# The modulation stage of a two-layer kernel spread over the stages behind it

## The chip, the cores and the metric

The program runs on one core of a Trainium2 chip. The metric is the device time of one execution in microseconds, of which three timed runs are given, and one profiled execution whose trace the rows below come from. The engines are TensorE (PE: matmuls, with PEld for its weight loads), VectorE (DVE), ScalarE (ACT), GpSimd (POOL) and SyncE (SP), which issues most DMAs. Each runs its own instructions in order and waits on semaphores.

## The reference

Two layers work on x of 8 sequences x 512 tokens x 256. Each layer has a modulation: `mod = silu(c) @ wmod`, with c (8, 256) and wmod (256, 1536), split into six rows of 256 for each sequence. The first two (shift, and scale plus 1) modulate the layer norm ahead of the mixer, the third is the gate on the mixer's output, the fourth and fifth modulate the norm ahead of the experts, the sixth is the gate on their output. The gates become `sign * max(|g|, 0.25)`.

    mod = (silu(c) @ wmod).reshape(8, 6, 1, 256)
    h = layernorm(x) * (1 + ca) + sa;  x = x + ga * mixer(h)
    h = layernorm(x) * (1 + cb) + sb;  x = x + gb * experts(h)

Layer 0's mixer is a Mamba block (input product, convolution over 4 taps, silu, a scan over time with 16 states for each of 512 channels, output product); its experts take 2 of 8 with a capacity. Layer 1's mixer is an attention over channel correlations, with experts 2 of 8 without a capacity.

## The kernel before

The program is a list of stages with a barrier of all engines between them: `setup`, `mamba`, `route` 0, `experts_by_place` (layer 0), `mixer` (layer 1), `route` 1, `experts` (layer 1).

`setup` computes the modulation of both layers. SP loads cT and wmod of each layer, ident, below and iota, and writes zeroed spare rows behind x1, out and wtab (L120 to L128). ScalarE takes the silu (L145). For each layer TensorE makes the rows, 8 x 1536 with the sequences on the partitions (L156), and the columns, the first two of the six as 128 x 8 blocks (L163). VectorE copies both, builds the gates' sign steps on the rows, and adds 1 to the scales (L172 to L193). SP then stores rows 2 to 5 as `modrow` in memory (L131), and the columns stay on the chip as `modT`.

`mamba` works one sequence ("batch" b) at a time in a pipeline of periods. A period has 32 places, one for each unit of the scan. Each engine has a table of events (place, step); a place beyond 31 falls in a later period, so that place 51 of batch b is done in period b+1 at q = 19, beside place 19 of batch b+1. The scan of batch b is in period b+2. In a place the events come first, in the table's order, and then the scan's unit. The unit q of a scan:

- SP loads bc q, the rows B and C broadcast over the partitions, into one of four buffers (L365), once GpSimd has finished unit q-4.
- VectorE multiplies du by B (L509, into `wp`) and scans (L515, into `w`), with dA from ScalarE (L386).
- GpSimd multiplies by C (L576), and TensorE adds the result up in `yacc` (L605).

The front of a batch (places 10 to 59): TensorE turns x (L631), ScalarE evacuates with modT as scale and bias (L392), TensorE makes the products `in` 0 to 7, `conv` 0 to 3, `xb` and `dt` in two banks (L647), each evacuated by ScalarE (L392); then silu (L452), softplus (L462, L464), clip (L532) and du (L537). ScalarE does all that in one order with its dA. The tail (places 98 to 127): gated output (L522), the products `out` 0 to 3 (L680), residual with the gate (L547, L551), statistics of the new norm, modulation with the stored rows (L424 on ScalarE, L580 and L584 on GpSimd), a second turn (L691) and the logits (L698, L561). SP loads the residual and the modulation rows `rep` (L337, L339), copies the gates of layer 0 into h0 in eight DMAs (L346), and stores x1 and h2. The last three periods are the drain; the last has only the tail of batch 7.

`route` ranks the tokens on VectorE and builds the lists with one-hot matmuls. In `route` 0 SP also copies the gates of layer 1 into h1, eight DMAs of 512 KB (L754), and waits for them. `mixer` loads its weights, xa and xi first (L1569 to L1587), and then one xa and xi a round.

Of the kernel before, what the change touches and what calls it, by code (L numbers as in the profile page):

```python
# [98 lines left out]
def setup(nc, io, keep):  # L99

    with ExitStack() as ctx:
        r = Room(nc, ctx, "set", keep)
        cT = r.sb("cT", [P, 2, KD, B])
        sT = r.sb("sT", [P, 2, KD, B])
        wmod = r.sb("wmod", [P, 2, KD, 6 * D])
        row = r.sb("row", [B, 2, 6 * D])
        sgn = r.sb("sgn", [B, 2, 2, D])
        rowp = r.ps("rowp", [B, 3, 512])
        colp = r.ps("colp", [P, 2 * KD, B])
        c_in, w_in, consts = r.sig("c_in", 32), r.sig("w_in", 32), r.sig("consts", 48)  # L110
        silu_c, row_mm, row_cp, col_mm, col_cp = r.sig("silu_c"), r.sig("row_mm"), r.sig("row_cp"), r.sig("col_mm"), r.sig("col_cp")
        step, row_ok, row_out = r.sig("step"), r.sig("row_ok"), r.sig("row_out")
        spare = r.sb("spare", [P, SPARE * D])
        ones_ok, spare_ok, spare_out = r.sig("ones_ok"), r.sig("spare_ok"), r.sig("spare_out", 48)
        block = ctx.enter_context(nc.Block())

        @block.sync
        def _(sp):
            for ly in range(2):
                sp.dma_start(cT[:, ly], io["cT"][ly]).then_inc(c_in.sem, 16)  # L120
                sp.dma_start(wmod[:, ly], io["wmod"][ly].rearrange("(k p) n -> p k n", p=P)).then_inc(w_in.sem, 16)
            sp.dma_start(keep["ident"][:, :], io["ident"]).then_inc(consts.sem, 16)
            sp.dma_start(keep["below"][:, :], io["below"]).then_inc(consts.sem, 16)
            sp.dma_start(keep["iota"][:, :], io["iota"]).then_inc(consts.sem, 16)
            sp.wait_ge(spare_ok.sem, 1)
            for name in ("x1", "out"):
                sp.dma_start(io[name][T:].rearrange("(p s) d -> p (s d)", s=SPARE), spare[:, :]).then_inc(spare_out.sem, 16)
            sp.dma_start(io["wtab"][0:1], spare[0:1, 0:1]).then_inc(spare_out.sem, 16)  # L128
            sp.wait_ge(row_ok.sem, 2)
            for ly in range(2):  # L130
                sp.dma_start(io["modrow"][ly], row[:, ly, 2 * D:]).then_inc(row_out.sem, 16)  # L131
            sp.wait_ge(row_out.sem, 32)
            sp.wait_ge(consts.sem, 48)
            sp.wait_ge(spare_out.sem, 48)

        @block.gpsimd
        def _(pool):
            pool.memset(keep["ones"][:, :], 1.0).then_inc(ones_ok.sem, 1)
            pool.memset(spare[:, :], 0.0).then_inc(spare_ok.sem, 1)
            pool.wait_ge(ones_ok.sem, 1)  # L140

        @block.scalar
        def _(act):
            act.wait_ge(c_in.sem, 32)
            nc.scalar.activation(sT[:, :, :, :], cT[:, :, :, :], ACT.Silu).then_inc(silu_c.sem, 1)  # L145

        @block.tensor
        def _(pe):
            pe.wait_ge(silu_c.sem, 1)
            pe.wait_ge(w_in.sem, 32)  # L150
            for ly in range(2):
                if ly:
                    pe.wait_ge(row_cp.sem, ly)
                for n in range(3):
# [1845 lines left out]
```

## Time and profile before

| | |
|---|---|
| timed runs, median (lowest to highest) | 2974.09 us (2971.82 to 2974.28) |
| profiled execution, own time | 2975.12 us |
| its span | 2973.3 us, 33061 instructions |
| PE, DVE, ACT, POOL busy | 85%, 72%, 51%, 45% of the span |
| setup | 0 to 34.6 us |
| mamba | 34.6 to 1226.6 us |
| route 0 | 1226.6 to 1270.3 us |

Busy shares are means over stages with different limits, so they do not say what bounds one of them. The timelines are read for the idle time ahead of an instruction: in brackets stands how long its engine had been idle, and what released it. The waits give the sum of such idle times for each pair.

### The profile page before, as it was taken

Reading aid. Unit: us, or ns where it says so; the run is one execution under the profiler, and the core shown is the slowest. Engines: PE = TensorE matmul, PEld = TensorE weight load, DVE = VectorE, ACT = ScalarE, POOL = GpSimd, SP = SyncE. Lnnn points to the kernel's source line nnn. Section 1 sums busy time; section 2 is a strip of 40 time slices with the busy share of each in tenths; the row PEclk is TensorE's granted clock in tenths of the full one; section 3 lists DMA queues with packets and bytes.
Section 4 is the critical chain, followed back from the end, with each engine's and each line's share of the span. In section 5 each row is a group of like instructions: output and inputs, shape, how many; then the busy total and the mean of one; then the engine's idle time right before and its main releaser. Section 6 shows DMA issues by size and latency. Waiting matters only on the chain. (4 is left out here: it accounts for less than half of the span.)

```text
span 2973.3 us, 33061 instructions
## 1 busy us (share of the span) xinstructions
PE 2536.4 (85%) x11182; PEld 1676.4 (56%) x11182; DVE 2150.7 (72%) x1840; ACT 1508.2 (51%) x2475; POOL 1335.5 (45%) x792
## 2 busy tenths in 40 slices
PE   5889898999989676579999947898989747999998
PEld 2334343434444232379999933454444336999997
DVE  1189999999999999534444417887979756777775
ACT  2565757666673633155665522322222014888886
POOL 0055666656665656356666410000000006778775
PEclk7999999999999988689999978998999866999999
DMA  4156565655556555354454240010101005888885
GB/s 138 44 143 169 144 169 129 163 149 149 155 136 152 132 155 142 66 153 101 108 116 100 43 117 0 15 43 14 43 0 43 0 29 168 249 257 256 255 250 152
DMA packets 233731, 360.04 MB, mean 121 GB/s; under 512 B 26194, under 2 KB 141650, under 8 KB 233634
## 3 DMA queue, kind: packets, MB, share of 16 engines
q1 hardware_dynamic: 195074, 299.73, 36.3%
q0 software_dynamic: 38400, 59.09, 9.2%
q8 instruction: 44, 0.72, 0.1%
q14 instruction: 53, 0.43, 0.1%
q10 hardware_dynamic: 160, 0.07, 0.0%
HBM read 320.16 MB, written 47.05 MB: 124 GB/s over the span
## 5 line engine op out<-in xcount | busy, mean ns | idle before, releaser
L576 POOL TENSOR_TENSOR mam_w<-mam_w,mam_bc 128x1024 f32<-128x1024 f32 x256 | 601.5, 2350 | 556.0 <-DVE mam_wp L509 556.0
L605 PE MATMUL mam_yacc<-mam_w,keep_ident 128*128 128x512 f32 x1024 | 515.3, 629 | 114.3 <-POOL mam_w L576 113.3
L515 DVE TENSOR_TENSOR_SCAN mam_w<-mam_dA,mam_wp 128x1024 f32<-128x1024 f32 x256 | 585.5, 2287 | 36.8 <-ACT mam_dA L386 6.7
L1882 PE MATMUL mix_bank<-mix_prod,keep_ident 128*128 128x512 f32 x864 | 404.5, 626 | 70.8 <-DVE mix_prod L1750 31.3
L605 PEld LDWEIGHTS mam_yacc<-mam_w,keep_ident 128*128 128x128 f32 x1024 | 190.7, 196 | 391.5 <-POOL mam_w L576 206.9
L386 ACT ACTIVATE mam_dA<-mam_delta,mam_a_neg 128x511 f32<-128x511 f32 x512 | 332.9, 711 | 127.3 <-DVE mam_w L515 126.9
L762 POOL TENSOR_SCALAR rt_tile_id<-keep_iota,rt_tile 128x72 fp32r<-128x72 f32 (+1 forms) x64 | 41.5, 663 | 753.3 <-DVE rt_tile L875 753.3
L509 DVE TENSOR_TENSOR mam_wp<-mam_du,mam_bc 128x1024 f32<-128x1024 f32 x256 | 344.6, 1346 | 31.6 <-DMA mam_bc<-s_bc 6.4
L1882 PEld LDWEIGHTS mix_bank<-mix_prod,keep_ident 128*128 128x128 f32 x864 | 171.5, 201 | 290.0 <-issue 216.9
L647 PE MATMUL mam_fb<-mam_xs,mam_w_conv 128*128 128x512 f32 x512 | 239.6, 594 | 3.5 <-ACT mam_raw L392 3.5
L1125 PE MATMUL ex_hp<-ex_xTs,ex_w1s 128*128 128x256 f32 x1872 | 232.4, 284 | 6.8 <-issue 4.9
L1125 PE MATMUL ex_yp<-ex_w2s,ex_hids 128*128 128x256 f32 x1872 | 231.7, 283 | 0.9 <-DVE ex_w2s L1082 0.9
L1125 PEld LDWEIGHTS ex_hp<-ex_xTs,ex_w1s 128*128 128x128 f32 x1872 | 228.0, 191 | 7.5 <-issue 5.1
L1125 PEld LDWEIGHTS ex_yp<-ex_w2s,ex_hids 128*128 128x128 f32 x1872 | 224.7, 188 | 1.1 <-DVE ex_w2s L1082 1.1
L1425 PE MATMUL ex_hp<-ex_xTs,ex_w1s 128*128 128x384 f32 x1152 | 210.8, 342 | 5.3 <-DVE ex_xTs L1384 5.3
L1425 PE MATMUL ex_yp<-ex_w2s,ex_hids 128*128 128x256 f32 x1728 | 210.9, 283 | 1.1 <-DVE ex_y L1391 1.1
L1425 PEld LDWEIGHTS ex_hp<-ex_xTs,ex_w1s 128*128 128x128 f32 x1152 | 205.6, 191 | 5.9 <-DVE ex_xTs L1384 3.6
L1425 PEld LDWEIGHTS ex_yp<-ex_w2s,ex_hids 128*128 128x128 f32 x1728 | 206.6, 188 | 1.3 <-DVE ex_y L1391 1.3
L1404 DVE TENSOR_TENSOR ex_hids<-ex_hid,ex_hids 128x768 fp32r<-128x768 f32 x96 | 92.0, 958 | 138.4 <-ACT ex_hids L1358 138.4
L1353 ACT ACTIVATE ex_hid<-ex_hp,ex_b 128x384 f32<-128x384 f32 x192 | 104.9, 571 | 159.9 <-PE ex_hp L1425 157.2
L1002 POOL DMA_INDIRECT out<-ex_y,keep_dest x78 | 157.4, 2018 | 62.0 <-DVE ex_y L1097 50.2
L647 PEld LDWEIGHTS mam_fb<-mam_xs,mam_w_conv 128*128 128x128 f32 x512 | 97.4, 191 | 129.2 <-issue 129.2
(251 smaller groups left out, 3817.5 us busy)
## 6 DMA issues: line engine op xcount, KB each, us to landing
mam_bc<-s_bc SPq DMA_DIRECT2D x256, 512.0 KB, 4.9
ex_w<-in_w SPq DMA_DIRECT2D x94, 1024.0 KB, 5.7
s_h<-s_modrow SPq DMA_DIRECT2D x16, 512.0 KB, 11.3
ex_b<-in_b SPq DMA_DIRECT2D x47, 128.0 KB, 3.8
mam_x<-in_x SPq DMA_DIRECT2D x8, 512.0 KB
mam_xres<-in_x SPq DMA_DIRECT2D x8, 512.0 KB, 7.6
mam_rep<-s_modrow SPq DMA_DIRECT2D x8, 512.0 KB, 8.4
s_x<-mam_x SPq DMA_DIRECT2D x8, 512.0 KB, 5.9
```

Source lines behind the costliest of these rows:

```text
L386: ins = nc.scalar.activation(dA[q % 4][:, m, 1:], delta[par][:, m0 + m, 1:], ACT.Exp, scale=a_neg[:, m0 + m, n:n + 1])
L509: nc.vector.tensor_tensor(wp[:, :, :], du[par][:, m0:m0 + 2, :], bn, ALU.mult).then_inc(bu_ok.sem, 1)
L515: nc.vector.tensor_tensor_scan(w[q % 4][:, :, :].rearrange("p m t -> p (m t)"), dA[q % 4][:, :, :].rearrange("p m t -> p (m t)"), wp[:, :, ...
L576: nc.gpsimd.tensor_tensor(w[q % 4][:, :, :], w[q % 4][:, :, :], cn, ALU.mult).then_inc(hc_ok.sem, 1)
L605: ins = nc.tensor.matmul(yacc[:, m, :], ident[:, :], w[q % 4][:, m, :], start=False, stop=(q % NS == NS - 1))
L647: ins = nc.tensor.matmul(bank[kind, i][0:rows, :], todo[n][0], todo[n][1], start=(n == 0), stop=(n == len(todo) - 1))
L1002: pool.indirect_dma_start(io["out"], bass.IndirectOffsetOnAxis(ap=keep["dest"][:, n * SB + s:n * SB + s + 1], axis=0), y[n % 2][:, s, :], ...
L1125: mm = nc.tensor.matmul(out, a(i), b(j), start=(n == 0), stop=(n == 3 * len(terms) - 1))
L1353: nc.scalar.activation(hid[:, m, :], hp[m % 4][:, 0:R], ACT.Gelu, bias=b1[t.wb][:, m:m + 1]).then_inc(h_ok.sem, 1)
L1404: V.tensor_tensor(hids[t.par][:, LO, m - 1:m + 1, :], hid[:, m - 1:m + 1, :], hids[t.par][:, HI, m - 1:m + 1, :].bitcast(F32), ALU.subtrac ...
L1425: mm = nc.tensor.matmul(out, a(i), b(j), start=(n == 0), stop=(n == 3 * len(terms) - 1))
L1882: mm = nc.tensor.matmul(bank[:, b0 + i, :], ident[:, :], prod[n % 4][:, 512 * i:512 * (i + 1)], start=a, stop=z)
```

## The change

`setup` is gone. Its parts go into the stages behind it.

- The columns of layer 0 are made at the head of `mamba`: SP loads cT of both layers, x of batch 0, wmod of layer 0 and ident ahead of the stage's other loads, and below and iota behind them. TensorE makes the 16 column products first of all, VectorE copies them at place 8. wmod lies in a buffer of su, the rows in a buffer of delta, the products in the banks of wp and yacc, before these are first used.
- The rows of layer 0 are made at place 51 (TensorE) and place 53 (VectorE) of batch 0, and stored by SP at place 60. The first gate copy waits for the store.
- wmod of layer 1 is loaded by SP at place 107 of batch 6, once `out` 3 of that batch is done. Its columns and rows are made in the last period, by TensorE at place 107 and by VectorE at place 116 of batch 7. SP stores them at the end of the stage, behind its waits for the other stores.
- The spare rows are zeroed and written in `route` 0, and the gate copies of layer 1 are issued in the first round of `mixer`, which waits for them at its end.

```diff
@@ -94,103 +94,6 @@
-def setup(nc, io, keep):
...
+        cT = h2[:, 0, 0:2 * KD * B].rearrange("p (l k b) -> p l k b", l=2, k=KD)
+        sT = r.sb("sT", [P, 2, KD, B])
+        wmod = [su[1 - ly][:, 0:3 * KD, :].rearrange("p a b -> p (a b)").rearrange("p (k n) -> p k n", k=KD) for ly in range(2)]
+        row = [delta[1 - ly][0:B, 0:3, :].rearrange("p a b -> p (a b)") for ly in range(2)]
+        sgn = [delta[1 - ly][0:B, 3, :].rearrange("p (g d) -> p g d", g=2) for ly in range(2)]
         wp = r.ps("wp", [P, 2, L])
         yacc = r.ps("yacc", [P, 2, L])
+        rowp = [wp[0:B, 0, :], wp[0:B, 1, :], yacc[0:B, 0, :]]
+        colp = yacc[:, 1, 0:2 * KD * B].rearrange("p (c b) -> p c b", b=B)
         fb = [r.ps(f"fb{i}", [P, L]) for i in range(2)]
         tb = [r.ps(f"tb{i}", [P, L]) for i in range(2)]
 
...
         def _(sp):
+            for ly in range(2):
+                sp.dma_start(cT[:, ly], io["cT"][ly]).then_inc(c_in.sem, 16)
             sp.dma_start(x[:, :, :], one(x_dram, 0)).then_inc(x_in.sem, 16)
+            sp.dma_start(wmod[0], io["wmod"][0].rearrange("(k p) n -> p k n", p=P)).then_inc(wmod_in.sem, 16)
+            sp.dma_start(keep["ident"][:, :], io["ident"]).then_inc(ident_in.sem, 16)
...
+            sp.dma_start(keep["below"][:, :], io["below"]).then_inc(consts.sem, 16)
+            sp.dma_start(keep["iota"][:, :], io["iota"]).then_inc(consts.sem, 16)
...
+            def store_row(ly):
+                sp.wait_ge(row_ok.sem, row_ok.at(ly))
+                sp.dma_start(io["modrow"][ly], row[ly][:, 2 * D:]).then_inc(row_out.sem, 16)
+
+            def store_row0(b, par):
+                if not before(b):
+                    store_row(0)
+
+            def load_wmod1(b, par):
+                if isinstance(b, int) and b == B - 2:
+                    sp.wait_ge(t_mm.sem, t_mm.at(b, 2))
+                    sp.dma_start(wmod[1], io["wmod"][1].rearrange("(k p) n -> p k n", p=P)).then_inc(wmod_in.sem, 16)
+
...
+                    if not before(b) and n == 0:
+                        sp.wait_ge(row_out.sem, row_out.at(0))
...
-            periods(sp, [(0, load_x), (57, store_bc)] + [(67 + 8 * n, copy_gate(n)) for n in range(4)] + [ (101, load_tail), (116, store_x1), (127, store_h2)], unit)
+            periods(sp, [(0, load_x), (57, store_bc), (60, store_row0)] + [(67 + 8 * n, copy_gate(n)) for n in range(4)] + [ (101, load_tail), (107, load_wmod1), (116, store_x1), (127, store_h2)], unit)
             sp.wait_ge(x1_out.sem, 16 * B)
             sp.wait_ge(h2_out.sem, 16 * B)
             sp.wait_ge(gates_out.sem, gates_out.at(0))
+            sp.wait_ge(consts.sem, consts.at(0))
+            store_row(1)
+            sp.wait_ge(row_out.sem, row_out.at(1))
 
...
+            act.wait_ge(c_in.sem, c_in.at(1))
+            nc.scalar.activation(sT[:, :, :, :], cT[:, :, :, :], ACT.Silu).then_inc(silu_c.sem, 1)
...
+                    act.wait_ge(mod_ok.sem, mod_ok.at(0))
...
+                    if isinstance(b, int) and b == 1:
+                        act.wait_ge(row_out.sem, row_out.at(0))
...
+            def columns(ly):
+
+                dve.wait_ge(col_mm.sem, col_mm.at(ly))
+                nc.vector.tensor_copy(keep["modT"][:, ly, 0:KD, :], colp[:, 0:KD, :]).then_inc(mod_ok.sem, 1)
+                nc.vector.tensor_scalar(keep["modT"][:, ly, KD:, :], colp[:, KD:, :], 1.0, None, ALU.add).then_inc(mod_ok.sem, 1)
+
+            def rows(ly):
+
+                dve.wait_ge(row_mm.sem, row_mm.at(ly))
+                nc.vector.tensor_copy(row[ly][:, 0:2 * L].rearrange("b (n c) -> b n c", n=2), wp[0:B, :, :]).then_inc(row_cp.sem, 1)
+                nc.vector.tensor_copy(row[ly][:, 2 * L:], yacc[0:B, 0, :]).then_inc(row_cp.sem, 1)
+                dve.wait_ge(row_cp.sem, row_cp.at(ly))
...
+                nc.vector.tensor_scalar(m[:, 4, :], m[:, 4, :], 1.0, None, ALU.add).then_inc(row_ok.sem, 1)
+
+            def modulation1(b, par):
+                if isinstance(b, int) and b == B - 1:
+                    columns(1)
+                    rows(1)
+
...
+            dve.wait_ge(ident_in.sem, ident_in.at(0))
...
-            periods(dve, [(7, offset_x), (58, clip), (59, times_u),
+            periods(dve, [(7, offset_x), (8, columns0), (53, rows0), (58, clip), (59, times_u),
                           (82, gated(0)), (98, gated(1)), (107, residual(0)), (109, residual(1)),
-                          (115, offset_x1), (127, logits)], unit)
+                          (115, offset_x1), (116, modulation1), (127, logits)], unit)
...
+            def columns(ly):
+                for c in range(2 * KD):
+                    for k in range(KD):
+                        mm_ = nc.tensor.matmul(colp[:, c, :], wmod[ly][:, k, c * P:(c + 1) * P], sT[:, ly, k, :], start=(k == 0), stop=(k == KD - 1))
+                mm_.then_inc(col_mm.sem, 1)
+
+            def rows(ly):
+                for n in range(3):
+                    for k in range(KD):
+                        mm_ = nc.tensor.matmul(rowp[n], sT[:, ly, k, :], wmod[ly][:, k, n * 512:(n + 1) * 512], start=(k == 0), stop=(k == KD - 1))
+                mm_.then_inc(row_mm.sem, 1)
+
+            def modulation1(b, par):
+                if isinstance(b, int) and b == B - 1:
+                    pe.wait_ge(wmod_in.sem, wmod_in.at(1))
+                    pe.wait_ge(h_ok.sem, h_ok.at(b))
+                    pe.wait_ge(z_ok.sem, z_ok.at(b))
+                    columns(1)
+                    rows(1)
+
+            def rows0(b, par):
+                if not before(b):
+                    rows(0)
+
+            pe.wait_ge(silu_c.sem, 1)
+            pe.wait_ge(wmod_in.sem, wmod_in.at(0))
+            columns(0)
             pe.wait_ge(ready.sem, 6 + MD)
 
...
-            periods(pe, events + [(100, out(0)), (102, out(1)), (104, out(2)), (105, out(3)), (120, turn2), (123, logits)], unit)
+            periods(pe, events + [(51, rows0), (100, out(0)), (102, out(1)), (104, out(2)), (105, out(3)), (107, modulation1), (120, turn2), (123, logits)], unit)
...
+        spare = r.sb("spare", [P, SPARE * D])
+        spare_ok, spare_out = r.sig("spare_ok"), r.sig("spare_out", 48)
...
-                for b in range(B):
-                    sp.dma_start(io["h1"][b * L:(b + 1) * L, 1, :], io["modrow"][1][b:b + 1, 3 * D:].to_broadcast([L, D])).then_inc(gates_out.sem, 16)
-                sp.wait_ge(gates_out.sem, gates_out.at(0))
+                sp.wait_ge(spare_ok.sem, 1)
+                for name in ("x1", "out"):
+                    sp.dma_start(io[name][T:].rearrange("(p s) d -> p (s d)", s=SPARE), spare[:, :]).then_inc(spare_out.sem, 16)
+                sp.dma_start(io["wtab"][0:1], spare[0:1, 0:1]).then_inc(spare_out.sem, 16)
+                sp.wait_ge(spare_out.sem, spare_out.at(0))
...
+            pool.memset(spare[:, :], 0.0).then_inc(spare_ok.sem, 1)
...
+                if s is not None and prv is None:
+                    for b in range(B):
+                        sp.dma_start(io["h1"][b * L:(b + 1) * L, 1, :], mod[b:b + 1, 3 * D:].to_broadcast([L, D])).then_inc(gates_out.sem, 16)
...
-        stages = [lambda: setup(nc, io, keep), lambda: mamba(nc, io, keep), lambda: route(nc, io, keep, 0),
+        stages = [lambda: mamba(nc, io, keep), lambda: route(nc, io, keep, 0),
```

TensorE in the second period, where the names are those of the products: w_dt is `dt`, w_in with hT is `in`, w_conv is `conv`. Before:

```order
L647 MATMUL mam_fb<-mam_dbcT,mam_w_dt 128x512 [waits mam_dt_ev,mam_xb_ev]
L647 MATMUL mam_fb<-mam_dbcT,mam_w_dt 128x512 [waits mam_in_ev,mam_xb_ev]
L647 MATMUL mam_fb<-mam_hT,mam_w_in 128x512 [waits mam_dt_ev,mam_turn_ev]
L647 MATMUL mam_fb<-mam_hT,mam_w_in 128x512
L647 MATMUL mam_fb<-mam_xs,mam_w_conv 128x512 [waits mam_dt_ev,mam_in_ev]
L647 MATMUL mam_fb<-mam_xs,mam_w_conv 128x512 x5
```

The convolution of batch 1 stands right behind its `in` 3. The same place after the change:

```order
L665 MATMUL mam_fb<-mam_dbcT,mam_w_dt 128x512 [waits mam_dt_ev,mam_xb_ev]
L665 MATMUL mam_fb<-mam_dbcT,mam_w_dt 128x512 [waits mam_in_ev,mam_xb_ev]
L665 MATMUL mam_fb<-mam_hT,mam_w_in 128x512 [waits mam_dt_ev,mam_turn_ev]
L665 MATMUL mam_fb<-mam_hT,mam_w_in 128x512
L587 MATMUL mam_wp<-mam_su,mam_sT 8x512 x4
L587 MATMUL mam_yacc<-mam_su,mam_sT 8x512 x2
L665 MATMUL mam_fb<-mam_xs,mam_w_conv 128x512 [waits mam_dt_ev,mam_in_ev]
L665 MATMUL mam_fb<-mam_xs,mam_w_conv 128x512 x5
```

Six row matmuls now stand between the two. SP in the period in which batch 7 is scanned (xres and rep are the tail's loads of batch 6, bc the scan's), before:

```order
L337 DMA mam_xres<-in_x 128x4x256 [waits mam_h2_ok,mam_x1_ok]
L339 DMA mam_rep<-s_modrow 128x1024
L365 DMA mam_bc<-s_bc 128x2x512 [waits mam_hc_ok] x15
L351 DMA s_x<-mam_x 128x4x256 [waits mam_x1_ok]
L365 DMA mam_bc<-s_bc 128x2x512 [waits mam_hc_ok] x11
```

The fifteen bc loads follow each other, each with a wait for its buffer. After the change:

```order
L256 DMA mam_xres<-in_x 128x4x256 [waits mam_h2_ok,mam_x1_ok]
L258 DMA mam_rep<-s_modrow 128x1024
L299 DMA mam_bc<-s_bc 128x2x512 [waits mam_hc_ok] x6
L271 DMA mam_su<-in_wmod 128x2x1536 [waits mam_t_mm]
L299 DMA mam_bc<-s_bc 128x2x512 [waits mam_hc_ok] x9
L285 DMA s_x<-mam_x 128x4x256 [waits mam_x1_ok]
L299 DMA mam_bc<-s_bc 128x2x512 [waits mam_hc_ok] x11
```

The load of wmod, with its wait for TensorE's `out` 3, stands between the sixth and the seventh of the fifteen, and the seventh is bc 11.

## Rows read from the trace of the kernel before

**Rows 1.** Timeline, 0 to 35 us (start, duration, engine, line; idle before in brackets).
```profile
7.78 0.23 ACT L145 ACTIVATE set_sT<-set_cT 128x32 f32<-128x32 f32 x1 [5.79 <-DMA set_cT<-in_cT]
...
11.94 7.71 PE L156 MATMUL set_rowp<-set_wmod,set_sT 128*8 128x512 f32 x12 [11.94 <-DMA set_wmod<-in_wmod]
...
21.49 5.32 PE L156 MATMUL set_rowp<-set_wmod,set_sT 128*8 128x512 f32 x12
...
26.74 1.95 PE L163 MATMUL set_colp<-set_sT,set_wmod 128*128 128x8 f32 x16
...
31.26 0.62 SPq L131 DMA_DIRECT2D s_modrow<-set_row  x2
34.61 0.42 SPq L311 DMA_DIRECT2D mam_x<-in_x  x1
```

**Rows 2.** Timeline of ScalarE and TensorE, 35 to 50 us.
```profile
39.33 0.26 ACT L375 ACTIVATE mam_a_neg<-mam_a_neg 128x64 f32<-128x64 f32 x1 [3.44 <-DMA mam_vecs<-in_vecs]
...
49.55 1.94 PE L631 MATMUL mam_fb<-keep_ident,mam_x 128*128 128x128 f32 x8 [20.86 <-ACT mam_x L417]
```

**Rows 3.** Timeline of TensorE, ScalarE and VectorE, 120 to 145 us.
```profile
124.94 5.31 PE L647 MATMUL mam_fb<-mam_xs,mam_w_conv 128*128 128x512 f32 x12
...
132.08 0.58 ACT L392 ACTIVATE mam_raw<-mam_fb 128x512 f32<-128x512 f32 x1
...
139.98 0.60 ACT L392 ACTIVATE mam_raw<-mam_fb 128x512 f32<-128x512 f32 x1 [5.57 <-PE mam_fb L647]
...
143.25 2.29 DVE L515 TENSOR_TENSOR_SCAN mam_w<-mam_dA,mam_wp 128x1024 f32<-128x1024 f32 x1 [6.22 <-ACT mam_dA L386]
```

**Rows 4.** Waits of VectorE, 143 to 1188 us (total, times, longest us).
```profile
DVE mam_w L515 <- ACT mam_dA L386: 6.7, 2, 6.2
DVE mam_wp L509 <- DMA mam_bc<-s_bc: 6.4, 4, 3.6
```

**Rows 5.** Timeline, mamba's end and route 0, 1190 to 1271 us.
```profile
1219.05 1.97 PE L691 MATMUL mam_tb<-keep_ident,mam_h 128*128 128x128 f32 x8 [16.45 <-POOL mam_h L584]
...
1225.32 0.19 DVE L561 TENSOR_SCALAR keep_logits<-mam_tb 128x32 f32<-128x32 f32 x1 [13.26 <-PE mam_tb L698]
...
1226.59 25.92 SPq L754 DMA_DIRECT2D s_h<-s_modrow  x8
...
1266.60 0.23 DVE L888 SCALAR_TENSOR_TENSOR keep_dest<-rt_either,rt_unused 128x72 int32<-128x72 f32 x1
...
1270.33 0.39 SPq L1257 DMA_DIRECT2D ex_w<-in_w  x1
```

**Rows 6.** Waits of SP, 1215 to 1272 us (total, times, longest us).
```profile
SPq L708 <- DMA s_h<-s_modrow: 16.9, 1, 16.9
...
SPq L370 <- DMA s_h<-mam_h: 2.6, 1, 2.6
```

**Rows 7.** Windows: us, busy us by engine, granted PE clock, DMA share, GB/s.
```profile
0.70:8.40 7.70, 0.00 (x0) 0.00 (x0) 0.00 (x0) 1.51 (x2) 1.52 (x2) 1.00 0.82 290
...
61.00:151.00 90.00, 80.43 (x184) 33.70 (x183) 12.25 (x9) 45.79 (x81) 2.60 (x2) 0.96 0.12 37
...
118.00:122.00 4.00, 3.99 (x9) 1.33 (x9) 0.00 (x0) 1.97 (x3) 0.00 (x0) 1.00 0.90 252
```

**Rows 8.** Timeline of SP, TensorE and VectorE in batch 7's scan, 1095 to 1104 us.
```profile
1095.76 0.36 SPq L365 DMA_DIRECT2D mam_bc<-s_bc  x1
...
1101.37 1.89 PE L680 MATMUL mam_tb<-mam_w_out,mam_su 128*128 128x256 f32 x8
...
1103.67 1.22 DVE L509 TENSOR_TENSOR mam_wp<-mam_du,mam_bc 128x1024 f32<-128x1024 f32 x1
```

**Rows 9.** DMA issues of the page: count, KB each, median us to landing.
```profile
mam_bc<-s_bc SPq DMA_DIRECT2D x256, 512.0 KB, 4.9
```

**Rows 10.** Timeline of SP in the mixer, 1749 to 1864 us.
```profile
1749.31 0.58 SPq L1582 DMA_DIRECT2D mix_xi<-s_x  x1
1863.55 0.38 SPq L1569 DMA_DIRECT2D mix_xa<-s_x  x1
```

More of the change, by code:

```diff
@@ L96, in moments @@
     nc.vector.scalar_tensor_tensor(mom[:, 2, 0:n], mom[:, 1, 0:n], D / 4.0, mom[:, 2, 0:n], ALU.mult, ALU.add).then_inc(sig.sem, 1)
-def setup(nc, io, keep):
[L101 to L154, printed above, removed]
-                    for k in range(KD):
-                        mm = nc.tensor.matmul(rowp[:, n, :], sT[:, ly, k, :], wmod[:, ly, k, n * 512:(n + 1) * 512],
-                                              start=(k == 0), stop=(k == KD - 1))
-                mm.then_inc(row_mm.sem, 1)
-                if ly:
-                    pe.wait_ge(col_cp.sem, ly)
-                for c in range(2 * KD):
-                    for k in range(KD):
-                        mm = nc.tensor.matmul(colp[:, c, :], wmod[:, ly, k, c * P:(c + 1) * P], sT[:, ly, k, :],
-                                              start=(k == 0), stop=(k == KD - 1))
-                mm.then_inc(col_mm.sem, 1)
-        @block.vector
-        def _(dve):
-            n = 0
-            for ly in range(2):
-                dve.wait_ge(row_mm.sem, ly + 1)
-                nc.vector.tensor_copy(row[:, ly, :].rearrange("b (n c) -> b n c", n=3), rowp[:, :, :]).then_inc(row_cp.sem, 1)
-                dve.wait_ge(row_cp.sem, ly + 1)
-                m = row[:, ly, :].rearrange("b (m d) -> b m d", m=6)
-                gate = m[:, 2:6:3, :]
-                nc.vector.tensor_scalar(sgn[:, ly], gate, 0.0, 2.0, ALU.is_ge, ALU.mult).then_inc(step.sem, 1)
-                n += 1
-                dve.wait_ge(step.sem, n)
-                nc.vector.tensor_scalar(sgn[:, ly], sgn[:, ly], 1.0, None, ALU.subtract).then_inc(step.sem, 1)
-                n += 1
-                dve.wait_ge(step.sem, n)
-                nc.vector.tensor_tensor(gate, gate, sgn[:, ly], ALU.mult).then_inc(step.sem, 1)
-                n += 1
-                dve.wait_ge(step.sem, n)
-                nc.vector.scalar_tensor_tensor(gate, gate, 0.25, sgn[:, ly], ALU.max, ALU.mult).then_inc(step.sem, 1)
-                n += 1
-                dve.wait_ge(step.sem, n)
-                nc.vector.tensor_scalar(m[:, 4, :], m[:, 4, :], 1.0, None, ALU.add).then_inc(row_ok.sem, 1)
-                dve.wait_ge(col_mm.sem, ly + 1)
-                nc.vector.tensor_copy(keep["modT"][:, ly, 0:KD, :], colp[:, 0:KD, :]).then_inc(step.sem, 1)
-                n += 1
-                nc.vector.tensor_scalar(keep["modT"][:, ly, KD:, :], colp[:, KD:, :], 1.0, None, ALU.add).then_inc(col_cp.sem, 1)
@@ L589, in _, with rows0 @@
         def _(pe):
+            def columns(ly):
[15 more added lines that the diff above has]
+                    rows(1)
+            def rows0(b, par):
+                if not before(b):
+                    rows(0)
+            pe.wait_ge(silu_c.sem, 1)
+            pe.wait_ge(wmod_in.sem, wmod_in.at(0))
+            columns(0)
             pe.wait_ge(ready.sem, 6 + MD)
@@ L1591, in _ @@
             sp.wait_ge(h_out.sem, 16 * NST)
+            sp.wait_ge(gates_out.sem, gates_out.at(0))
         @block.scalar
```

27 lines of the change are left out of this document (26 added, 1 removed).

## The prediction

> **What bounds the kernel now.** I read the timeline of the first 35 us first. The set-up stage is a chain with nothing beside it: both wmod tables are there at 11.94, TensorE and VectorE work through two layers, the rows are stored at 31.26, and the mamba stage issues its first load at 34.61 [rows 1]. There nothing happens until the small vectors land: ScalarE starts at 39.33, and 10.2 us of its chain later TensorE turns the first block at 49.55 [rows 2]. The next timeline shows what ends last before the first scan at 143.25: TensorE is busy almost without a gap, ScalarE evacuates its banks in order, and the first dA stands behind the evacuation at 139.98, which waits 5.57 us for TensorE. VectorE idles 6.22 us before its scan, for dA [rows 3]. From there on VectorE is the bound until the drain: in 1045 us it waits 6.7 us for dA (6.2 of it that first wait) and 6.4 us for bc loads [rows 4]. So each us that VectorE waits in the scans is one us of the kernel, and so is each us that TensorE gains or loses before 140. At mamba's end the logits' chain is last [rows 5]. In route 0 a DMA is last, by the waits of SP [rows 6].
>
> **The sum, step by step.** It is made against the profiled execution: span 2973.3 us, own time 2975.12 us, 1.0 above the median 2974.09 of the three timed runs.
>
> First loads and columns. The stage, its barrier and the second layer's work go. SP issues cT, x, wmod of layer 0 and ident ahead of the two small loads: 16 + 512 + 1536 + 64 + 32 + 6 KB, or 2.22 MB, until vecs is there. The loads queue behind each other: cT of layer 1 (8 KB) was seen only at 7.78, behind wmod of layer 0 (1.59 MB in all), and both wmods (3.16 MB) at 11.94 [rows 1]. That is 2.65 us per MB, so 2.22 MB would be there at 7.78 + 0.63 x 2.65 = 9.45. The stretch 0.7 to 8.4 moved 290 GB/s x 7.7 us = 2.23 MB, which agrees [rows 7]. For the pieces of x, a_neg and ident, smaller than wmod's, I add 0.55 and take 10.0. ScalarE's chain starts there instead of at 39.33: **-29.3 us**. Bounds: vecs at 8.4, the end of that stretch, is -30.9; all 2.22 MB at the 252 GB/s of 118 to 122 us, begun at 2.0 and seen 1 us later, is 11.8, or -27.5 [rows 7]. The 16 column matmuls (1.95 us [rows 1]) run when wmod lands, some 9 us ahead of TensorE's first turn, now at 20.2; the two column operations of VectorE lie in its wait beside scaled x, silu and its table lie before vecs. w_in and w_conv (3 MB more) land by 10 + 3 x 2.65 = 18; TensorE first uses w_in after the turn, at 23, so they hide; were they later than that, it would cost what they are late.
>
> The Trainium skill, DMA: Bandwidth & Descriptors, section Anatomy of one DMA — SWDGE (gpsimd) path, puts a DMA at a fixed 2.0 us plus its bytes at 436 GB/s. By that 2.22 MB issued from 0.7 on would be there at 7.8 us, the first term would be -31.5 and the time 2955; the silu at 7.78 with 1.59 MB speaks for the slower slope.
>
> Rows of layer 0. Six matmuls of 512 columns, which the trace shows as 12 in 5.32 us [rows 1], go on TensorE behind `in` 3 of batch 1 and ahead of the convolution at 124.94. They stand before the matmuls whose evacuation precedes the first dA, so the scan starts later by their time less one overlap: **+5.2 us**. Bounds: 0, if ScalarE is the one that is late (its evacuation at 132.08 had no wait ahead of it), and 7.7, the first 12 of the set-up, at the lower clock [rows 1, 3]. Beside it VectorE does the rows' seven operations. In the set-up they took from the end of the row matmuls at 26.7 to the store at 31.26, 4.5 us [rows 1]; now, in before's times, from 130.1 to about 134.7. Clip, du and the first product follow and end at 139.5 if bc is there. SP's row store waits for 134.7 too, and behind it on SP stand x of batch 2 and the first bc loads: bc 0 is issued at 136, lands behind 512 KB of x at about 142.5, its product ends at 143.7, and dA is there only at 143.2 + 5.2 = 148.4. So this is hidden by 4.7 us. The first gate copy waits for the stored row and comes before bc 3, which is needed some 15 us after it is issued.
>
> wmod of layer 1. SP waits at place 107 for `out` 3 of batch 6, which TensorE ends at 1101.37 + 1.89 = 1103.26. Behind SP's wait stands bc 11 of batch 7, before issued at 1095.76 and used at 1103.67 [rows 8]. It now follows at 1103.7, and 1.57 MB are ahead of it in the queue. It lands at 1103.26 + 4.9, the bc loads' median [rows 9], + 1.57 x 2.65 = 1112.3, and VectorE stands **+8.7 us**. Only once: bc 12 and 13 follow by 0.5 us each, and after them the release of a buffer gives every load its former lead. Bounds: 5.0 without the bytes ahead (1103.7 + 4.9), 10.9 with them at 252 GB/s.
>
> Drain. Columns and rows of layer 1 (1.95 + 5.3 us) go on TensorE into its wait of 16.45 us before the turn, VectorE's operations (some 4.8 us) into its wait of 13.26 us for the logits. SP's store waits for h2, whose own store is issued as the turn starts, at 1219.05, and waited for 2.6 us: 1222.0. Issued in 0.4 and landed in at most 2.7 (31.88 to the next stage's first load at 34.61), it is there by 1225.1, against the logits' end at 1225.51 [rows 1, 5, 6]. **0**, with bounds 0 and +1.5.
>
> Route 0. VectorE ended at 1266.83, but SP's wait for the eight gate copies lasted 16.9 us from 1252.5 on, to 1269.4, and the next stage issued at 1270.33. Mamba's last VectorE work ended at 1225.51 and route issued at 1226.59, 1.08 later; the same from 1266.83 is 1267.9: **-2.4 us** [rows 5, 6]. The spare rows' 1.5 MB are written in the stage's first 10 us. Bounds -1 and -2.6.
>
> Mixer. The eight copies go behind xi at 1749.31, and SP's next load is at 1863.55 [rows 10]; they took 43 us in route. **0**; if a load had stood in that stretch it would be late by some of it.
>
> Sum: -29.3 + 5.2 + 8.7 - 2.4 = -17.8, so 2957.3 against the profiled execution, 2956.3 against the median; I forecast 2957.
>
> **Rivals.**
> Row matmuls free (ScalarE or VectorE last before the scan): 2957 - 5.2 = 2952. For it speaks that ScalarE did not wait before 132.08; against it the 5.57 us that it waits for TensorE right after [rows 3].
> The wait at place 107 free, because bc 11 is in time: 2957 - 8.7 = 2948. `out` 3 would have to end before 1096; against it stands its row.
> Two collisions more. A bc load that comes late costs the scan up to 3.6 us before [rows 4], and the first gate copy now falls close to the first scans; with that and bc 12 late by as much, 2957 + 7.2 = 2964.
> The removed stage gives less than it took, because the loads are the start's bound: w_in, 3.3 MB down the queue, would have to come at 34 instead of 13 to eat 11 us: 2968 to 2975. The rates of rows 7 are against it.
> Slower: TensorE's clock in the front. The set-up's matmuls raised it (12 took 7.71 us, the next 12 5.32 [rows 1]); now TensorE comes to the front with 2 us of small matmuls behind it. Were the granted clock at 0.50 (1.2 GHz) in 61 to 151, where it was 0.96, the 80.4 us of work there [rows 7] would grow by up to 75 us: 3032. It decides from 18/75, a quarter of the stretch. Against it: TensorE had idled 20.86 us before the front, whose 8 turns took 1.94 us at 0.50 as well [rows 2], and it rose all the same.
> The Trainium skill, TensorE: Matmul & The Clock Gate, section What's actually happening, says that the throttled level is the default and activity releases it. By that a start without the set-up's matmuls is a cold one; the rows show a cold one before too.
>
> **Chances.** Forecast 0.62 (its own range 2952 to 2962), row matmuls free 0.09, wait free 0.07, more collisions 0.12, loads bound 0.06, clock 0.04. What a measurement of this kernel can tell from no change is 0.2%, or 5.9 us, so faster means below 2968.1 and slower above 2980. Faster is 0.62 + 0.09 + 0.07 + 0.12 = 0.90, same 0.06, slower 0.04. For 8 in 10 the range goes from 2948 to 2965.
>
> **What would show it.** ScalarE's a_neg at 9 to 11 us and TensorE's first turn near 20; the first scan near 119 (143.25 - 29.3 + 5.2); among VectorE's waits one for bc of 8 to 9 us near 1079; SP's last landing in mamba before the logits' end; the stage after route 0 starting 1 us behind VectorE's last operation; SP's eight gate copies near 1732 with nothing waiting for them. Wrong would be: a scan that starts at 114, a bc wait under 5 us, a wait for bc in the first units of batch 0, or a clock at 0.50 past 40 us.

## The result, and the profile after

| | before | after |
|---|---|---|
| median of 5 timed runs (us) | 2973.66 | 2959.68 |
| lowest to highest | 2971.82 to 2974.28 | 2955.32 to 2959.82 |
| ratio, 95% interval | | 0.9951 (0.9938 to 0.9965) |
| profiled execution: own time | 2975.12 | 2956.46 |
| its span | 2973.3 | 2954.7 |

The change makes the kernel 14.0 us faster by the medians, and 18.7 us between the two profiled executions. The two do not contradict each other: the profiled execution of before lies 1.5 us above its median and that of after 3.2 below, and 1.5 + 3.2 + 14.0 = 18.7. The forecast was -17.8 for the profiled executions, and 2957 for the time.

Of the page of after, the head and the first two engines:

```profile
span 2954.7 us, 33043 instructions
...
PE 2532.4 (86%) x11182; PEld 1674.3 (57%) x11182; DVE 2155.1 (73%) x1842; ACT 1508.3 (51%) x2475; POOL 1338.7 (45%) x793
```

The averages say nothing of the cause. That stands in the places at which something moved. The timeline of after (start, duration, engine, line, operation), 0 to 40 us:

```profile
3.50 0.23 ACT L312 ACTIVATE mam_sT<-mam_h 128x32 f32<-128x32 f32 x1 [1.51 <-DMA mam_h<-in_cT]
...
9.54 3.55 PE L581 MATMUL mam_yacc<-mam_sT,mam_su 128*128 128x8 f32 x16 [9.54 <-DMA mam_su<-in_wmod]
...
10.33 0.26 ACT L314 ACTIVATE mam_a_neg<-mam_a_neg 128x64 f32<-128x64 f32 x1 [5.29 <-DMA mam_vecs<-in_vecs]
...
20.54 1.94 PE L649 MATMUL mam_fb<-keep_ident,mam_x 128*128 128x128 f32 x8 [7.46 <-ACT mam_x L356]
...
27.93 7.72 PE L665 MATMUL mam_fb<-mam_hT,mam_w_in 128*128 128x512 f32 x12 [0.78 <-ACT mam_xs L331]
```

ScalarE's a_neg starts at 10.33 where it stood at 39.33, TensorE's first turn at 20.54 instead of 49.55 [rows 2]: the whole chain came forward by 29.0 us. The columns run in 9.54 to 13.1, in TensorE's wait.

The end of the front, 75 to 125 us of after, by engine:

```profile
79.34 3.78 PE L665 MATMUL mam_fb<-mam_hT,mam_w_in 128*128 128x512 f32 x4 [5.20 <-ACT mam_hT L331]
...
96.38 3.60 PE L587 MATMUL mam_wp<-mam_su,mam_sT 128*8 128x512 f32 x8
99.81 1.88 PE L587 MATMUL mam_yacc<-mam_su,mam_sT 128*8 128x512 f32 x4
101.62 5.42 PE L665 MATMUL mam_fb<-mam_xs,mam_w_conv 128*128 128x512 f32 x12
...
116.77 0.60 ACT L331 ACTIVATE mam_raw<-mam_fb 128x512 f32<-128x512 f32 x1 [5.57 <-PE mam_fb L665]
...
112.61 1.23 DVE L494 TENSOR_TENSOR mam_wp<-mam_du,mam_bc 128x1024 f32<-128x1024 f32 x1 [2.97 <-DMA mam_bc<-s_bc]
120.05 2.29 DVE L500 TENSOR_TENSOR_SCAN mam_w<-mam_dA,mam_wp 128x1024 f32<-128x1024 f32 x1 [6.20 <-ACT mam_dA L325]
```

The convolution moved from 124.94 to 101.62 [rows 3], that is 23.3 us and no longer 29: the row matmuls ahead of it take 5.3. ScalarE waits for TensorE as before, 5.57 us, and the first scan came forward by 143.25 - 120.05 = 23.2 us. VectorE's first product does wait 2.97 us for bc, but ends at 113.84, and the scan waits for dA until 120.05 anyway.

VectorE's waits in the scans of after, 118 to 1178 us (total, times, longest), and the place of the longest, batch 7's scan:

```profile
DVE mam_wp L494 <- DMA mam_bc<-s_bc: 16.4, 6, 8.8
DVE mam_w L500 <- ACT mam_dA L325: 6.2, 1, 6.2
```

```profile
1078.43 1.89 PE L698 MATMUL mam_tb<-mam_w_out,mam_su 128*128 128x256 f32 x8
...
1080.35 0.37 SPq L271 DMA_DIRECT2D mam_su<-in_wmod  x1
1080.77 1.55 SPq L299 DMA_DIRECT2D mam_bc<-s_bc  x3
...
1089.65 1.23 DVE L494 TENSOR_TENSOR mam_wp<-mam_du,mam_bc 128x1024 f32<-128x1024 f32 x1 [8.82 <-DMA mam_bc<-s_bc]
```

The waits for bc grew from 6.4 us to 16.4 [rows 4]. 8.8 of it are one wait: `out` 3 ends at 1080.32, SP issues wmod of layer 1 30 ns later, bc 11 behind it, and that bc is there 8.9 us after its issue. The product that stood at 1103.67 [rows 8] is at 1089.65: of the lead of 23 us 14.0 are left. The rest of the growth is 1.2 us in the first 330 us.

Mamba's end, route 0 and the next stage after the change, 1188 to 1255 us:

```profile
1188.10 1.85 PE L581 MATMUL mam_yacc<-mam_sT,mam_su 128*128 128x8 f32 x16
1189.88 3.60 PE L587 MATMUL mam_wp<-mam_su,mam_sT 128*8 128x512 f32 x8
...
1204.78 1.97 PE L709 MATMUL mam_tb<-keep_ident,mam_h 128*128 128x128 f32 x8 [9.59 <-POOL mam_h L572]
...
1209.29 0.31 SPq L262 DMA_DIRECT2D s_modrow<-mam_delta  x1
...
1211.06 0.19 DVE L546 TENSOR_SCALAR keep_logits<-mam_tb 128x32 f32<-128x32 f32 x1 [4.75 <-PE mam_tb L716]
...
1254.00 0.39 SPq L1279 DMA_DIRECT2D ex_w<-in_w  x1
```

TensorE still waits 9.59 us in front of the turn, out of 16.45 [rows 5], so the layer-1 matmuls lie in that wait. The logits end at 1211.25; SP waited 1.5 us for its row store, until about 1211.1, just under that. The next stage issues at 1254.00, 16.3 us earlier than before, and only 1.0 behind VectorE's last operation in route (1252.77 + 0.23).

The gate copies in the mixer, SP's timeline of after, 1725 to 1860 us:

```profile
1731.78 0.58 SPq L1605 DMA_DIRECT2D mix_xi<-s_x  x1
1732.40 28.12 SPq L1608 DMA_DIRECT2D s_h<-s_modrow  x8
1845.45 0.39 SPq L1592 DMA_DIRECT2D mix_xa<-s_x  x1
```

The eight copies are issued over 28 us of a stretch of 113 in which SP has nothing else to issue; the distance from xi to the next load is 113.67 us, and was 114.24 [rows 10].

The lead over before (us) along the kernel: a_neg 29.0, first turn 29.0, convolution of batch 1 23.3, first scan 23.2, bc 11's product 14.0, logits 14.3, next stage 16.3, xi in the mixer 17.5, end of the span 18.6. Everything up to 16.3 has a place; the last 2.3 us have none. 1.2 of them come in layer 0's experts, which the change does not touch, and 1.1 from the mixer on. Neither needs a cause in the change: from the start of the stage behind route 0 to the end of the span, the ten profiles of this case take 1698.4 to 1703.6 us (1703.0 in before, 1700.7 in after), and their programs differ there only by the gate copies in the mixer.

### The profile page after: what moved, and what is told of

It is laid out like the page before. It is cut to its first block and busy times, and to the rows that moved or that the text cites. A ratio compares the mean times of both kernels' runs of the same rounds, so it can differ in the third digit from the quotient of the medians.

```text
span 2954.7 us, 33043 instructions
## 1 busy us (share of the span) xinstructions
PE 2532.4 (86%) x11182; PEld 1674.3 (57%) x11182; DVE 2155.1 (73%) x1842; ACT 1508.3 (51%) x2475; POOL 1338.7 (45%) x793
```

## The experiments

All times are medians on the chip of the run. The two chips gave 2969.73 (first four runs) and 2970.41 (last four) for the kernel before; differences from it are more exact than the times. The changed kernel ran only on the first of the two, so e3 to e6 are compared with it by their differences from before. For e4 and e5 the interval of the ratio overlaps with the changed kernel's (0.9936 to 0.9969); there the effect is shown by the traces alone.

**The changed kernel once more** (after_again), to have it beside the others.

> The changed kernel itself, run again beside the others, so that its spread between runs is seen on one chip. If the 4 us between its timed runs (2955.3 to 2959.8) belong to the change, they appear here again, and the kernel before spreads by less. If they are the chip's, both kernels spread alike. The wait of VectorE for bc 11 of batch 7 should be 8.8 us again, since it follows from the order alone.

Measured: 2955.35 (2953.54 to 2956.92), ratio 0.9953 (0.9936 to 0.9969), -14.4 us. Its runs spread by 3.4 us and those of the kernel before by 6.7 on this chip, so the spread does not belong to the change. The wait at bc 11 is 8.5 us. The span from the first scan to the logits is 1087.3 us, where the first profile has 1091.0; the waits for bc outside that one place are 4.2 instead of 7.6 us, and these 3.4 are nearly the difference. The front also came out 2.2 us shorter (first scan at 117.86). TensorE's timeline in this run:

```profile
27.94 5.39 PE L665 MATMUL mam_fb<-mam_hT,mam_w_in 128*128 128x512 f32 x12 [0.78 <-ACT mam_xs L331]
```

The same twelve matmuls took 7.72 us above, begun at the same time. The windows do not tell why, since the granted clock reads 1.00 in both from 20 to 40 us; the durations do. The groups of instructions from 28 to 31 us (count, busy us, mean ns of one) of the first profile of after, then of this one:

```profile
L665 PE MATMUL mam_fb<-mam_hT,mam_w_in 128*128 128x512 f32 x4 | 3.8, 1094 | 0.8 <-ACT mam_xs L331 0.8
```

```profile
L665 PE MATMUL mam_fb<-mam_hT,mam_w_in 128*128 128x512 f32 x7 | 3.2, 603 | 0.8 <-ACT mam_xs L331 0.8
```

One took 1094 ns in the first and 603 in the second: by the durations TensorE was still at the lower of its two levels in the first, already at the higher in the second. In the nine profiles with this front the twelve took 5.39 us three times and 7.39 to 7.72 six times; no run shows what decides it. This, the early bc waits (3.4 us) and the 5.2 us by which the stages behind route 0 differ are the size of the spread of the timed runs, and of the 4.7 us between the two differences of the result.

**The load of wmod of layer 1 at place 128** (e1_wmod_late), behind all bc loads of batch 7:

```diff
-  ... (101, load_tail), (107, load_wmod1), (116, store_x1), (127, store_h2)], unit)
+  ... (101, load_tail), (116, store_x1), (128, load_wmod1), (127, store_h2)], unit)
```

> SP loads wmod of layer 1 at place 128 of batch 6, behind all bc loads of batch 7, instead of at place 107. Theory: the 8.8 us that VectorE waits for bc 11 come from this load and its wait alone, so the wait goes, the scan of batch 7 ends 8.8 us earlier, and nothing is late in its place, since TensorE needs the table only some 20 us after it is issued: about 2948 to 2951. Rival: bc 11 is late for another reason (the tail's loads of batch 6, or the shift of all loads against each other), or TensorE then waits for the table in the drain: the time stays within 3 us of the changed kernel.

Measured: 2945.46 (2943.23 to 2948.76), ratio 0.9916 (0.9900 to 0.9933), 9.9 us below the changed kernel on this chip. VectorE's waits in the scans:

```profile
DVE mam_wp L494 <- DMA mam_bc<-s_bc: 6.6, 3, 2.7
```

The long wait is gone, and with it the whole loss; nothing in the drain became late for it. In the profiles first scan to logits fell from 1087.3 to 1081.3, below before's 1082.07. The term of +8.7 was the price of a place, not of the work.

**The load at 107 without its wait** (e2_load_no_wait): the table goes into `raw`, whose last reader of that batch is long done, and SP waits for that one.

```diff
-  wmod = [su[1 - ly][:, 0:3 * KD, :]. ...
+  wmod = [held[:, 0:3 * KD, :]. ... for held in (su[1], raw)]
...
-                    sp.wait_ge(t_mm.sem, t_mm.at(b, 2))
+                    sp.wait_ge(silued.sem, silued.at(B - 1))
```

> wmod of layer 1 goes at the same place 107 into another buffer (raw, free since the silu of batch 7), so that SP needs no wait for TensorE. It measures the bytes alone. By the two-part reading (4.9 us of landing and the wait until 1103.26, then 2.65 us per MB for 1.57 MB) bc 11 is issued 0.4 us late and lands 4.2 us late, against 3.0 us of lead, so VectorE waits 1.2 to 2 us. Rival, that the bytes in the queue are the whole cost: a wait of 7 us or more. Rival, that the wait is the whole cost: no wait at all.

**The wait at 107 without the load** (e2b_wait_no_load): SP waits for `out` 3 at 107, the load itself stands at 128.

```diff
+            def wait_out(b, par):
+                if isinstance(b, int) and b == B - 2:
+                    sp.wait_ge(t_mm.sem, t_mm.at(b, 2))
...
-  (107, load_wmod1), (116, store_x1), (127, store_h2)
+  (107, wait_out), (116, store_x1), (128, load_wmod1), (127, store_h2)
```

> SP waits at place 107 for out 3 of batch 6 as in the changed kernel, but loads nothing there; the table comes at place 128. It measures SP's wait alone. By the two-part reading VectorE waits for bc 11 some 4.5 us (issued when out 3 ends, landed 4.9 us later). Rival, bytes alone: below 1 us. Rival, wait alone: 8.8 us.

Measured, one run each: 2941.52 and 2947.95; a single time says little here, so the reading rests on the traces. Timeline of the load without the wait, SP and VectorE:

```profile
1065.16 0.46 SPq L271 DMA_DIRECT2D mam_raw<-in_wmod  x1
1068.50 12.02 SPq L299 DMA_DIRECT2D mam_bc<-s_bc  x4
...
1075.84 0.67 DVE L532 TENSOR_TENSOR mam_x<-mam_tb,mam_rep 128x512 f32<-128x512 f32 x1
1076.42 1.22 DVE L494 TENSOR_TENSOR mam_wp<-mam_du,mam_bc 128x1024 f32<-128x1024 f32 x1
```

The product of unit 11 is the one behind the residual step of place 107 (L532). bc 11, the first of the four loads, goes out 3.3 us behind the table and is used 7.9 us later with no wait, as in before (1095.76 to 1103.67 [rows 8]). The expectation was a wait of 1.2 to 2 us, since it let both loads go out together. But SP reached the table 3.3 us before bc 11's buffer was free; of the 4.2 us of its bytes (1.57 x 2.65) only 0.9 then lay ahead of bc 11, which has 3.0 us to spare (7.9 less 4.9). So 1.57 MB in the queue cost nothing when they are issued with that lead. The wait without the load:

```profile
1076.82 0.87 SPq L303 DMA_DIRECT2D mam_bc<-s_bc  x2
...
1081.58 1.23 DVE L498 TENSOR_TENSOR mam_wp<-mam_du,mam_bc 128x1024 f32<-128x1024 f32 x1 [4.28 <-DMA mam_bc<-s_bc]
```

The wait alone costs 4.3 us, where 4.5 was expected: bc 11 is used 4.76 us after its issue. With the table ahead of it that was 8.88, so the bytes add 4.12 us, or 2.62 us per MB, against 2.65 in the prediction; issuing the table takes SP another 0.4. The wait takes the lead away, and only then do the bytes count: 0 and 4.3 apart, 8.8 together.

**Rows of layer 0 in TensorE's gap** (e3_rows_gap): place 43 instead of 51, behind the turn of batch 1.

```diff
-  periods(pe, events + [(51, rows0), (100, out(0)), ...
+  periods(pe, events + [(43, rows0), (100, out(0)), ...
```

> TensorE's row matmuls of layer 0 at place 43 of batch 0 instead of 51: behind the turn of batch 1, where it waits 5.2 us for ScalarE's hT. Theory: the rows cost the first scan 5.3 us because they stand in a stretch in which TensorE is the bound; in its gap they cost nothing, and as TensorE then does not idle, the next products may run at the higher clock from the start. The first scan starts 5.3 to 7 us before 120.05, and the time is 5 to 7 us under the changed kernel's. Rival: ScalarE or VectorE ends last before the scan as soon as TensorE is 5 us earlier (softplus, or the store of the rows ahead of the first bc loads), and then the scan starts less than 3 us earlier.

Measured: 2945.96 (2944.71 to 2948.80), ratio 0.9916 (0.9900 to 0.9933), -24.5 us against before, where the changed kernel gives -14.0 and -14.4. The first scan is at 112.15, 7.9 us earlier than in after, more than the 5.3 that the rows take and than the 7 that were expected at most. The time gained 10, of which the trace gives a place to these 7.9 only. TensorE's timeline shows why:

```profile
73.85 3.60 PE L587 MATMUL mam_wp<-mam_su,mam_sT 128*8 128x512 f32 x8
77.28 1.88 PE L587 MATMUL mam_yacc<-mam_su,mam_sT 128*8 128x512 f32 x4
79.11 1.98 PE L665 MATMUL mam_fb<-mam_hT,mam_w_in 128*128 128x512 f32 x4
80.93 3.60 PE L665 MATMUL mam_fb<-mam_su,mam_w_x 128*96 128x512 f32 x8
...
93.84 5.31 PE L665 MATMUL mam_fb<-mam_xs,mam_w_conv 128*128 128x512 f32 x12
```

Before, TensorE idled 5.20 us ahead of `in` 0 of batch 1, and the next four matmuls took 3.78 us, at the lower level (1.2 GHz). The same stands in after (79.34). With the gap filled by the rows these four take 1.98, at 2.4 GHz. Windows (us, busy us by engine, granted clock, DMA share, GB/s) of after, then of this kernel:

```profile
80.00:90.00 10.00, 10.00 (x19) 3.65 (x18) 0.00 (x0) 2.01 (x4) 0.00 (x0) 0.81 0.03 7
```

```profile
80.00:90.00 10.00, 9.99 (x23) 3.56 (x21) 3.48 (x7) 3.16 (x5) 0.00 (x0) 1.00 0.32 92
```

The granted clock goes from a mean of 0.81 to 1.00. So the gain at the convolution, 101.62 - 93.84 = 7.8 us, is 5.3 for the rows, 1.8 for the four matmuls, 0.5 for the eight behind them (4.06 to 3.60), and 0.2 since `in` 0 starts a little earlier. The Trainium skill, TensorE: Matmul & The Clock Gate, section HAM oscillation — how this bites in real kernels, has the rule that an idle gap throttles the array again and that the work behind it then pays; the two rows agree, with 2.3 us for a gap of 5.2. The sum of the prediction had no such term, since the gap was there before as well; it was to be gained, not lost.

**The small loads ahead of wmod** (e4_small_first): a_neg, vecs and ident are issued right behind x.

```diff
-            sp.dma_start(wmod[0], ...).then_inc(wmod_in.sem, 16)
+            for dst, src in ((a_neg[:, :, :], ...), (vecs[:, :, :], io["vecs"])):
+                sp.dma_start(dst, src).then_inc(small_in.sem, 16)
             sp.dma_start(keep["ident"][:, :], io["ident"]).then_inc(ident_in.sem, 16)
+            sp.dma_start(wmod[0], ...).then_inc(wmod_in.sem, 16)
```

> SP loads a_neg, vecs and ident ahead of wmod of layer 0. Theory: ScalarE's chain starts when vecs is there, and vecs waits only for the bytes ahead of it: 0.64 MB instead of 2.22 MB, which at 2.65 us per MB is 4.2 us earlier, so near 6.2 instead of 10.33, and all that follows by 4.2 us. wmod then comes at 9.6 to 10.5, its 16 products end by 14, ahead of the evacuation that needs them near 17.5. Rival: w_in, the columns or the first turn becomes the last, and the first scan comes less than 2 us earlier.

Measured: 2950.19 (2949.76 to 2950.62), ratio 0.9932 (0.9916 to 0.9949), -20.2 us against before. Its timeline, 0 to 20 us:

```profile
6.11 0.26 ACT L315 ACTIVATE mam_a_neg<-mam_a_neg 128x64 f32<-128x64 f32 x1 [1.61 <-DMA mam_vecs<-in_vecs]
...
11.40 3.55 PE L582 MATMUL mam_yacc<-mam_sT,mam_su 128*128 128x8 f32 x16 [11.40 <-DMA mam_su<-in_wmod]
...
16.32 1.94 PE L650 MATMUL mam_fb<-keep_ident,mam_x 128*128 128x128 f32 x8 [1.37 <-ACT mam_x L357]
```

The chain starts 4.2 us earlier (10.33 to 6.11) and keeps all of it: first turn 20.54 to 16.32. The columns end 1.4 us ahead of the turn. wmod landed at 11.40, 1.9 us later than in after (9.54) and not at 9.6 to 10.5 as expected, though only 102 KB more were ahead of it; the slope alone does not give that, and its cause is open. The first scan is at 113.78, 4.1 before that of the changed kernel in the execution whose clock rose early (117.86), as here. It was wmod's 1.57 MB that the small vectors stood behind: 4.2 / 1.57 = 2.7 us per MB.

**The gate copies back in route 0** (e5_gates_route), behind the spare rows, the one part of the change that touches route taken back:

```diff
+                for b in range(B):
+                    sp.dma_start(io["h1"][b * L:(b + 1) * L, 1, :], io["modrow"][1][b:b + 1, 3 * D:].to_broadcast([L, D])).then_inc(gates_out.sem, 16)
...
+                sp.wait_ge(gates_out.sem, gates_out.at(0))
```

> The gate copies of layer 1 back in route 0, behind the spare rows; otherwise the changed kernel. Theory: route 0 was bound at its end by these copies, 2.4 us behind VectorE's last operation, and now has 1.5 MB more in front of them (4 us of traffic) and starts with them later, so its next stage begins 5 to 8 us behind VectorE's last operation instead of 1.2; the mixer is unchanged: 2.4 to 7 us above the changed kernel. Rival: the copies were hidden in route and the gain of the stage boundary came from elsewhere: no difference at the boundary, below 1 us.

Measured: 2961.35 (2958.64 to 2963.93), ratio 0.9967 (0.9955 to 0.9980), -9.1 us against before, some 5 us less than the changed kernel gives. SP's wait in route 0 of this kernel, then its timeline:

```profile
SPq L780 <- DMA s_h<-s_modrow: 17.7, 1, 17.7
```

```profile
1251.72 0.23 DVE L914 SCALAR_TENSOR_TENSOR keep_dest<-rt_either,rt_unused 128x72 int32<-128x72 f32 x1
...
1258.18 0.39 SPq L1283 DMA_DIRECT2D ex_w<-in_w  x1
```

The next stage starts 6.2 us behind VectorE's last operation, against 1.0 in after and 3.5 before (1266.83 to 1270.33 [rows 5]). A DMA is last in route as soon as the copies are there. They take as long as before from their first issue (43 us), but this comes 4.4 us behind the logits' end instead of 1.1, with the spare rows issued ahead of them. Moving them is worth 2.5 us against before and 5.2 in the changed kernel.

**All three together** (e6_all: e1, e3 and e4).

> The three repairs in one kernel: wmod of layer 1 behind the bc loads, rows of layer 0 in TensorE's gap, the small loads ahead of wmod. Theory: the terms are separate, so they add up, 8.8 + 5.3 to 7 + 4.2, some 18 to 20 us under the changed kernel, near 2938 to 2941. Rival: with the front 10 us shorter, the loads of the front (w_conv, or the rows' store ahead of the first bc loads) end last, and the sum is 12 to 15 us.

Measured: 2932.13 (2929.99 to 2935.88), ratio 0.9873 (0.9856 to 0.9889), -38.3 us against before, so some 24 under the changed kernel (38.3 - 14.0 or 14.4), where 18 to 20 was expected. VectorE's timeline and waits:

```profile
108.08 2.29 DVE L501 TENSOR_TENSOR_SCAN mam_w<-mam_dA,mam_wp 128x1024 f32<-128x1024 f32 x1 [6.22 <-ACT mam_dA L326]
...
1188.69 0.19 DVE L547 TENSOR_SCALAR keep_logits<-mam_tb 128x32 f32<-128x32 f32 x1 [4.75 <-PE mam_tb L717]
```

The first scan is 12.0 us earlier than in after, the sum of 7.9 and 4.1; the logits 22.4 earlier, of which 8.8 are bc 11's wait and 1.3 the other bc waits (7.6 to 6.3). So the three add up; what goes beyond 18 to 20 is the clock in the gap (2.3) and those other waits. From the stage behind route 0 on it is another 2.3 us shorter than after, within the spread of these stages. It beats both kernels, and its interval lies apart from theirs.

## Why the prediction was right, term by term, and where it was off

- **First loads and columns, -29.3**: -29.0. vecs was taken to be there at 10.0 and a_neg started at 10.33, so the faster slope that the prediction weighed, with 7.8, did not hold here. That the loads of one queue follow at 2.65 us per MB held again for wmod alone (2.7, e4) and for wmod in the scan (2.62, e2b against after). The price of the columns was mis-sized: taken from the set-up at 1.95 us, they took 3.55, nearly twice as long; TensorE had done nothing before them, and by the duration it was at its lower level. They were hidden by 7.46 us, so this cost nothing.
- **Rows of layer 0, +5.2**: 5.3, read from `in` 3 to the convolution. From turn to scan the front grew by 5.8 us in the profiled execution; 0.36 of the other 0.5 was lost ahead of `in` 3, 0.23 of it in the twelve `in` matmuls after the turn (7.49 us in before, 7.72 in after), and 0.12 lies behind the convolution. That the first product is hidden was right, by 6.2 us, where 4.7 was worked out.
- **wmod of layer 1, +8.7**: 8.8, and the two halves of the sum, 4.9 for the landing and 1.57 x 2.65 = 4.2, were measured apart as 4.8 and 4.1. "Only once" was right too. "Two collisions more" did not come: the other bc waits were 6.4 before, and 7.6, 4.2 and 6.6 in three kernels with the change's early gate copy (after, after_again, e1).
- **Drain, 0**: the lead was 14.0 us at bc 11's product and 14.3 at the logits, so nothing was lost. But the step was closer than worked out. h2's store was waited for by 4.0 us, not 2.6, the row store went out at 1209.29 instead of 1207.7 (1222.0 less 14.26), and landed in 1.5 us, not 2.7. The two errors cancelled, with 0.1 us to spare. In e2 and e6 the store of h2 took 4.4 us, the row store landed 0.2 to 0.3 us behind the logits, and VectorE began route 1.57 to 1.60 us behind them instead of 1.22: there the step costs 0.4.
- **Route 0, -2.4**: -2.1 from the logits (lead 14.26) to the next stage (16.33). SP's part is the forecast, -2.5, with 1.0 us behind VectorE's last operation; VectorE itself took 0.4 us longer for its work in route.
- **Mixer, 0**: SP waits there for ScalarE only, as before, and the distance between the loads around it did not grow in after (113.67 against 114.24; 113.67 to 116.10 in the eight profiles with the copies there, so a cost below 1 us would not be seen).
- **Start**: the clock did not stay low. The rival that ended slower needed 0.50 in a quarter of 61 to 151 us; after 36 us the matmuls ran at their full rate (twelve in 5.31 to 5.42 us), but for the stretch behind the gap of 5.2 us.

The step that missed is the last one, from the sum to the time. The terms of the profile came to -16.3 at the next stage, where -17.8 was forecast; that the spans of the two profiled executions differ by 18.6, close to the forecast, is in part luck, by the 2.3 us of the stages behind. The terms missed by 1.5 (0.3 too much for the first loads, 0.6 too little for the front, 0.2 for the scans, 0.3 too much for route), and the median moved by 14.0 only. The forecast took the profiled execution of before, 1.0 above the median of three runs, for a typical one, and one execution of a kernel differs from the next by more than that: 2.3 us by the moment at which TensorE's clock rises in the front, some 3 by the bc waits of the first 330 us, and up to 5 by the stages behind route 0. These were within the range and were not in the working. That the gain of 14.0 is due to the same terms is shown only for the profiled executions; which of the short or long fronts the other runs had no record shows.

## What to carry to other kernels

A semaphore wait in a DMA queue that runs ahead of its consumer costs the lead of everything behind it; put the load where its condition already holds, or give it a buffer whose reader is long done. Its bytes are then free if its head start and the slack of the load behind it cover them (3.3 and 3.0 us against 4.2 here). Work that a removed stage leaves behind belongs in a gap that its engine has anyway: in TensorE's gap the rows cost nothing and also kept the clock up, ahead of a full stretch they cost their whole time. In a queue at the start of a kernel order the loads by who waits first, not by which stage they came from: 38 KB behind 1.57 MB cost 4.2 us.
